# Second expert layer of two batches as three bf16 products, with the halves made by ScalarE and GpSimd

### Which function is being tuned?

```python
# stage 0: mixture of 8 experts, top 2 of them per token
h = norm_over_tokens(norm(x)) * gamma(subject) + beta(subject)
gates = renormalised_top2(softmax(h @ router_w))            # combine [tokens, 8]
hid = relu(einsum('nd,edf->nef', h, exp_w1) + exp_b1)       # 8 experts, 512 hidden
eout = einsum('nef,efd->ned', hid, exp_w2) + exp_b2         # the second expert layer
x = x + einsum('ned,ne->nd', eout, combine)
# stage 1: one step of a finite-difference scheme in both axes, then max(., 0)
# stage 2: adaptive norm, attention of 16 heads with bias and mask, feed-forward 128-512-128
# stage 3: adapter 128-32-128 with an expert matrix picked per batch, last norm
```

### What does the change do?

- Groups 1 and 2 (batches 2 and 3) compute the second layer as `hi*w_hi + hi*w_lo + lo*w_hi` in bf16. ScalarE rounds `exp_w2` (`split2`) and the hidden rows (`high`) to bf16, GpSimd makes the remainders (`low2`, `lows`). Group 0 stays in fp32.
- Of the eight low halves of the first layer's weights VectorE makes two and GpSimd six (`split`).
- ScalarE takes the copies of the gates, of the head selector and all copies of the selected heads.
- Three of the norms are written as scalar_tensor_tensor.
- The load of the ids moves from SyncE's queue to ScalarE's, and some tiles share memory with others, with waits for that.
- All four orders are new.

```diff
+HALVES_RING, HALVED = 4, 1
+LOW_DVE = 2
...
+def halved(t, e):
+    return (t - HALVED) * E + e
...
+        w2_parts = sb("w2_parts", [128, 2, E, FF], BF16)
+        halves = sb("halves", [128, HALVES_RING, 2, 512], BF16)
+        qk = sb("qk", [128, 2, UH, B * S], BF16)    # chosen_w now lies in qk
-        pT, cT = sb("pT", [128, PT_RING, 512]), sb("cT", [128, 2, 512])
+        pT = w_in[:, 1, E - PT_RING:E, :]
+        after = w2_parts[...]                       # cT, cx, cxT and ff_tanh lie in it
...
 # GpSimd
+            def split(e):
+                pool.wait_ge(s["w1_hi"], e + 1)
+                pool.tensor_tensor(w_parts[:, 1, e, :], w_in[:, 0, e, :], w_parts[:, 0, e, :], ALU.subtract).then_inc(s["w1_rest"], 1)
+            def low2(e):
+                pool.wait_ge(s["w2_hi"], e + 1)
+                pool.tensor_tensor(w2_parts[:, 1, e, :], w_in[:, 1, e, :], w2_parts[:, 0, e, :], ALU.subtract).then_inc(s["w2_lo"], 1)
+            def lows(t, e):
+                k, m = halved(t, e), step_of(t, e, 0)
+                pool.wait_ge(s["hid_hi"], k + 1)
+                if k >= HALVES_RING:
+                    pool.wait_ge(s["y_mm"], E * HALVED + k - HALVES_RING + 1)
+                pool.tensor_tensor(halves[:, k % HALVES_RING, 1, :], hid[:, m % HID_RING, :], halves[:, k % HALVES_RING, 0, :], ALU.subtract).then_inc(s["hid_lo"], 1)
 # VectorE
                 for b in batches(t):
-                    last = dve.tensor_scalar(dst[:, b, :], src[:, b, :], mean_var[k][:, b, 0:1], rstd[k][:, b:b + 1], ALU.subtract, ALU.mult)
+                    last = dve.scalar_tensor_tensor(dst[:, b, :], src[:, b, :], mean_var[k][:, b, 0:1], rstd[k][:, b:b + 1].to_broadcast([128, D]), ALU.subtract, ALU.mult)
...
-            def gateT_copy(t): ...                  # these three go to ScalarE
-            def selectors(): ...
-            def sel(t, k): ...
 # ScalarE
+            def split2(e):
+                act.wait_ge(in_w[1][e // 2], 16)
+                act.activation(w2_parts[:, 0, e, :], w_in[:, 1, e, :], ACT.Copy).then_inc(s["w2_hi"], 1)
+            def high(t, e):
+                k = halved(t, e)
+                act.wait_ge(s["relu"], step_of(t, e, STEPS[t]))
+                if k >= HALVES_RING:
+                    act.wait_ge(s["y_mm"], E * HALVED + k - HALVES_RING + 1)
+                m = step_of(t, e, 0)
+                act.activation(halves[:, k % HALVES_RING, 0, :], hid[:, m % HID_RING, :], ACT.Copy).then_inc(s["hid_hi"], 1)
...
 # TensorE, in second(t, e)
+                if t >= HALVED:
+                    pe.wait_ge(s["hid_hi"], halved(t, e) + 1)
+                    for c in range(FC):
+                        hi, part = halves[:, at, 0, c * S:(c + 1) * S], slice(c * D, (c + 1) * D)
+                        pe.matmul(to, hi, w2_parts[:, 0, e, part], start=(c == 0), stop=False)
+                        pe.matmul(to, hi, w2_parts[:, 1, e, part], start=False, stop=False)
+                    pe.wait_ge(s["hid_lo"], halved(t, e) + 1)
+                    for c in range(FC):
+                        last = pe.matmul(to, halves[:, at, 1, c * S:(c + 1) * S], w2_parts[:, 0, e, c * D:(c + 1) * D], start=False, stop=(c == FC - 1))
+                    last.then_inc(s["y_mm"], 1)
+                    return
 # orders: the middle of GpSimd's list, before and after
-        mask.5 mask.6 root2.0 products.1 mask.7 mask.8 mask.9 mask.10 mask.11 mask.12 mask.13 root2.1 shift.0 shift.1 shift.2 mask.14 shift.3
+        split.6 low2.3 low2.4 low2.5 low2.6 low2.7 split.7 adapter mask.0 mask.1 mask.2 mask.3 mask.4 lows.1.0 lows.1.1 products.0 lows.1.2 lows.1.3
+        lows.1.4 mask.5 mask.6 root2.0 lows.1.5 lows.1.6 lows.1.7 mask.7 mask.8 lows.2.0 mask.9 products.1 lows.2.1 mask.10 lows.2.2 lows.2.3
+        mask.11 shift.0 root2.1 lows.2.4 lows.2.5 shift.1 lows.2.6 lows.2.7 shift.2 shift.3 shift.4 products.2 mask.12 shift.5 shift.6 residual.0
 # VectorE's list: the mask stands after weigh.0.3 and before weigh.0.4 (before the change, after weigh.0.5)
```

More of the change, by code:

```diff
@@ L78 @@
     "pe": """
[L79 to L98, removed]
-    "act": """
[L100 to L106, removed]
@@ L107 @@
-    "dve": """
[L108 to L118, removed]
@@ L119 @@
-    "pool": """
-        pads.1 constants.0 constants.1 root0.0 root1.0 pads.0 root0.1 adapter root0.2 root1.1 root1.2 mask.0 mask.1 products.0 mask.2 mask.3 mask.4
-        mask.5 mask.6 root2.0 products.1 mask.7 mask.8 mask.9 mask.10 mask.11 mask.12 mask.13 root2.1 shift.0 shift.1 shift.2 mask.14 shift.3
-        shift.4 shift.5 shift.6 products.2 shift.7 root2.2 shift.8 residual.0 mask.15 shift.9 residual.1 residual.2 shift.10 shift.11 shift.12
-        shift.13 shift.14 shift.15 root3.0 root3.1 root3.2 root3.3 root4.0 root4.1 root4.2 root4.3""",
+        warm.77 warm.36 warm.31 warm.97 warm.85 warm.111 warm.86 warm.34 warm.70 warm.38 warm.80 warm.107 warm.82 warm.106 warm.71 warm.78 warm.54
@@ new lines @@
+        warm.18 warm.102 warm.1 warm.84 warm.76 warm.92 warm.30 warm.79 warm.60 warm.108 warm.20 warm.62 warm.53 warm.99 warm.50 warm.0 warm.64
+        warm.68 warm.28 warm.12 warm.88 warm.83 warm.87 warm.94 warm.5 warm.46 warm.103 warm.66 warm.104 warm.32 warm.67 warm.19 warm.33 warm.44
+        warm.27 warm.41 joined embed warm.37 warm.49 warm.25 warm.24 warm.65 warm.59 warm.52 warm.11 hyper1 warm.63 norm0.0 warm.90 warm.14 warm.21
+        warm.35 warm.7 warm.9 style1 warm.69 warm.26 warm.51 warm.29 warm.96 warm.43 warm.105 warm.2 warm.110 warm.8 warm.101 warm.17 style2 warm.89
@@ new lines @@
+        warm.45 warm.58 warm.47 warm.22 warm.10 warm.57 warm.3 warm.16 warm.95 warm.98 warm.72 warm.23 warm.109 warm.4 warm.93 warm.61 warm.40
+        warm.15 warm.56 warm.55 warm.73 warm.39 warm.74 warm.42 warm.13 warm.112 warm.100 warm.75 warm.81 warm.48 warm.91 warm.6 first.0.0.0
+        first.0.0.1 logits.0 first.0.1.0 first.0.1.1 second.0.0 first.0.2.0 first.0.2.1 norm0.1 norm0.2 gateT.0 second.0.1 bias2.0 first.0.3.0
+        first.0.3.1 second.0.2 logits.1 first.0.4.0 first.0.4.1 second.0.3 first.0.5.0 first.0.5.1 second.0.4 gateT.1 first.0.6.0 logits.2 bias2.1
@@ new lines @@
+        first.0.6.1 first.0.7.0 second.0.5 first.0.7.1 first.1.0.0 second.0.6 first.1.1.0 first.1.2.0 second.0.7 gateT.2 first.1.3.0 l1a.0
+        second.1.0 first.1.4.0 second.1.1 first.1.5.0 l1b.0 l1c.0 ada l1d.0 first.1.6.0 first.1.7.0 second.1.2 second.1.3 first.2.0.0 first.2.1.0
+        second.1.4 second.1.5 first.2.2.0 cond_x.0 bias2.2 second.1.6 second.1.7 project.0.0 project.0.1 first.2.3.0 vee.0 sel.0.0 sel.0.1 l1a.1
+        second.2.0 second.2.1 scores.0 scores.1 l1b.1 first.2.4.0 first.2.5.0 l1c.1 l1d.1 scores.2 scores.3 first.2.6.0 first.2.7.0 second.2.2
@@ new lines @@
+        second.2.3 scores.4 probsT.0 cond_x.1 second.2.4 second.2.5 probsT.1 scores.5 project.1.0 project.1.1 second.2.6 second.2.7 vee.1 probsT.2
+        scores.6 scores.7 sel.1.0 l1a.2 probsT.3 sel.1.1 l1b.2 probsT.4 l1c.2 l1d.2 values.0 values.1 values.2 values.3 scores.8 scores.9 probsT.5
+        probsT.6 ctx.0 scores.10 cond_x.2 probsT.7 project.2.0 project.2.1 scores.11 cxT.0 probsT.8 sel.2.0 sel.2.1 vee.2 values.4 values.5 values.6
+        values.7 scores.12 scores.13 fold ctx.1 probsT.9 probsT.10 scores.14 scores.15 cxT.1 probsT.11 values.8 values.9 values.10 values.11 xb.0
@@ new lines @@
+        xb.2 x2.0 probsT.12 ctx.2 probsT.13 xb.1 x2.1 cxT.2 probsT.14 probsT.15 x2.2 values.12 values.13 values.14 values.15 norm3.0 norm3.1 ffb.3
+        xb.3 ctx.3 ffn1.0 norm3.2 cxT.3 ffn1.1 x2.3 ffn1.2 ffn2.0 ffn2.1 norm3.3 ffn2.2 x3T.0 x3T.1 ffn1.3 down.0 down.1 x3T.2 x2T.3 up.0 up.1
+        ffn2.3 down.2 down.3 x4.3 up.2 up.3""",
+    "act": """
+        joined embed split.0 split.1 softplus selectors split2.0 first.0.0.0 first.0.0.1 gates.0 split.2 first.0.1.0 first.0.1.1 split.3 split2.1
+        split2.2 split2.3 first.0.2.0 gateT.0 first.0.2.1 split.4 split.5 split.6 first.0.3.0 first.0.3.1 first.0.4.0 first.0.4.1 split2.4 split2.5
+        gates.1 split2.6 split2.7 split.7 first.0.5.0 first.0.5.1 gateT.1 first.0.6.0 first.0.6.1 first.0.7.0 gates.2 tables.0 angles first.0.7.1
+        first.1.0.0 first.1.1.0 high.1.0 high.1.1 first.1.2.0 gateT.2 first.1.3.0 high.1.2 first.1.4.0 high.1.3 high.1.4 first.1.5.0 high.1.5
+        first.1.6.0 first.1.7.0 high.1.6 high.1.7 first.2.0.0 high.2.0 first.2.1.0 first.2.2.0 high.2.1 high_qk.0.0 high_qk.0.1 first.2.3.0 sel.0.0
+        sel.0.1 high.2.2 high.2.3 tables.1 first.2.4.0 first.2.5.0 high.2.4 first.2.6.0 high.2.5 high.2.6 first.2.7.0 high.2.7 probsT.0 high_qk.1.0
+        high_qk.1.1 probsT.1 probsT.2 probsT.3 sel.1.0 sel.1.1 probsT.4 ctx.0 probsT.5 probsT.6 probsT.7 high_qk.2.0 high_qk.2.1 cxT.0 sel.2.0
+        sel.2.1 ctx.1 probsT.8 probsT.9 probsT.10 cxT.1 probsT.11 ctx.2 probsT.12 probsT.13 cxT.2 probsT.14 probsT.15 fold ctx.3 norm3.0 norm3.1
+        tables.2 ffn1.0 cxT.3 norm3.2 ffn1.1 ffn1.2 norm3.3 x3T.0 x3T.1 ffn1.3 down.0 down.1 x3T.2 x3T.3 down.2 down.3""",
```

(120 more changed lines are left out.)

9 lines of the change are left out of this document (4 added, 5 removed).

### What did one profiled run look like?

How to read it: one execution, slowest core, us unless ns; L and a number is a source line. 1 busy time by engine, 2 the same in 40 slices (tenths; PEclk the granted TensorE clock), 3 DMA queues, 4 the chain that set the end, 5 groups by cost and what they waited for, 6 DMA issues and landing times.

```text
span 120.3 us, 3339 instructions; the slowest of 8 cores (119.5 to 120.3 us)
## 1 busy us (share of the span) xinstructions
PE 111.1 (92%) x1201; PEld 100.8 (84%) x1201; DVE 99.2 (82%) x333; ACT 64.7 (54%) x172; POOL 58.1 (48%) x69
## 2 busy tenths in 40 slices
...
GB/s 21 154 268 297 302 260 311 320 278 248 286 263 285 298 121 8 0 0 0 0 5 0 0 5 0 3 3 5 0 0 5 0 3 0 5 0 0 5 22 65
DMA packets 10176, 11.57 MB, mean 96 GB/s; under 512 B 1360, under 2 KB 6800, under 8 KB 10032
## 3 DMA queue, kind: packets, MB, share of 16 engines
...
## 4 chain that ended last, share of the span: by engine, by line
PE 31%; DVE 15%; issue 5%; ACT 3%; DVEq 0%; ACTq 0%
PE bank L1181 5%; PE bank L1081 5%; DVE mx L749 3%; PE bank L1195 3%; DVE w_in L741 3%; PE bank L1129 2%; PE bank L1171 2%; PE bank L1263 2%; PE bank L1150 2%; PE bank L1151 1%; DVE st L531 1%; PE bank L1202 1%; DVE w_in L789 1%; ACT L843 1%; DVE mean_var L534 1%
## 5 line engine op out<-in xcount | busy, mean ns | idle before, releaser
L873 ACT ACTIVATE hid<-bank,cols 128x128 f32<-128x128 f32 (+1 forms) x96 | 30.5, 407 | 22.7 <-PE bank L1069 17.3
L1081 PE MATMUL bank<-w_in,hid 128*128 128x128 f32 x256 | 32.0, 278 | 0.5 <-DVE x L657 0.4
L1081 PEld LDWEIGHTS bank<-w_in,hid 128*128 128x128 f32 x256 | 30.0, 192 | 1.2 <-issue 1.0
L383 POOL TENSOR_TENSOR rstd<-var_eps,minus_half 128x1 f32<-128x1 f32 (+1 forms) x17 | 11.3, 667 | 36.5 <-DVE var_eps L537 20.6
L395 POOL TENSOR_TENSOR bias<-bias,mask_f 128x512 f32<-128x512 f32 x16 | 20.7, 1325 | 6.7 <-DVE mask_f L673 6.7
L1067 PE MATMUL bank<-hs_hi,w_parts 128*128 128x128 bf16 (+1 forms) x86 | 18.2, 238 | 0.0
L1069 PE MATMUL bank<-hs_lo,w_parts 128*128 128x128 bf16 (+1 forms) x86 | 18.2, 238 | 0.0
L1068 PE MATMUL bank<-hs_hi,w_parts 128*128 128x128 bf16 (+1 forms) x86 | 18.2, 238 | 0.0
L421 POOL TENSOR_TENSOR w_in<-w_in,mx 128x512 f32<-128x512 f32 x16 | 16.4, 1042 | 3.7 <-DVE mx L749 3.7
L895 ACT ACTIVATE pT<-bank 128x512 f32<-128x512 f32 x16 | 9.4, 599 | 8.2 <-PE bank L1181 6.9
L657 DVE SCALAR_TENSOR_TENSOR x<-bank,gate,x 128x128 f32<-128x128 f32 x32 | 10.3, 343 | 2.3 <-PE bank L1081 1.3
...
## 6 DMA issues: line engine op xcount, KB each, us to landing
...
```

The costliest lines, as they stand in the source:

```text
L383: pool.tensor_tensor(rstd[k][:, at], var_eps[k][:, at], minus_half[:, at], ALU.pow).then_inc(s[f"rstd{k}"], 1)
L873: last = act.activation(hid[:, m % HID_RING, at], banks[HIDDEN[m % 2]][:, at], ACT.Relu, bias=col("exp_b1", e * FC + PER_BANK[t] * p + c))
L1081: last = pe.matmul(tiles_of(Y, t, e % TOGETHER[t] * N[t])[:, b, :], hid[:, m % HID_RING, c0:c0 + S], w_in[:, 1, e, c * D:(c + 1) * D], sta ...
```

### How long did it take before?

| what | before |
|---|---|
| time, median of 3 runs | 122.33 us (122.27 to 122.51) |
| profiled execution: its time, and its slowest core's span | 122.24 us, 120.3 us |
| spans of the 8 cores | 119.5 to 120.3 us |
| granted TensorE clock, mean | 0.989 to 0.998 |
| TensorE busy | 111.1 us, 92% |
| VectorE busy | 99.2 us, 82% |
| ScalarE busy | 64.7 us, 54% |
| GpSimd busy | 58.1 us, 48% |
| DMA | 11.57 MB, in the first 42 us |

### What was expected?

The prediction took TensorE to bound the stretch from 60 to 75 us: 122.3 - 3.4 (bf16 products) + 0.7 (costs) = 119.6 us, range 117.6 to 122.4 us.

### Did it help?

Slower: a run takes 13.9% more time than it did.

| what | before | after |
|---|---|---|
| time, median of 4 runs | 122.3 us (122.14 to 122.51) | 139.15 us (137.87 to 139.52) |
| ratio, 95% interval | | 1.1387 (1.1345 to 1.1428) |
| profiled execution: its time and its slowest core's span | 122.24 us, 120.3 us | 137.87 us, 136.1 us |
| spans of the 8 cores | 119.5 to 120.3 us | 129.9 to 136.1 us |
| granted TensorE clock, mean | 0.989 to 0.998 | 0.925 to 0.964 |

A forecast was written before the change was run, and what follows sets the result against it.

The forecast's parts named there:

- term for the costs: Work moved to ScalarE and GpSimd: late low halves, late shifts and copies were put at 0.7 us in all.
- TensorE bounds the stretch: From 60 to 75 us TensorE, busy 14.91 of 15 us, sets the pace; bf16 products for sixteen experts save 3.4 us.
- price of the products: Second expert layer, batches 2 and 3: twelve bf16 products take 0.68 us per expert, replacing eight fp32 passes in 0.89 us.
- Masks can move ahead: GpSimd idled 6.7 us ahead of the masks; the new orders widen the mask earlier, so mask additions can run sooner.
- VectorE gives up 4 us: Copies and weight splits leave VectorE, about 4 us in the full stretch, beside TensorE's saving and not added to the sum.
- before the full stretch: Ahead of 60 to 75 us, GpSimd gets fourteen weight differences.
- The strongest way to slower: Masks stay; eight low halves (8.3 us) overfill GpSimd at 60 to 75 us by 5.8 us; kernel ends at 124.7 us.

### Why was the prediction wrong?

The main cause of the measured 139.15 us is that five of GpSimd's mask additions now run back to back beside VectorE's gate step. VectorE's instructions with two SBUF inputs wait for GpSimd's; one of eight columns took 6.37 us where it takes 0.17 us alone. TensorE waited 5.3 us for the weighing that stood behind, and came out of it at half clock. Leaving out these five additions brought 139.15 down to 130.65 us, while leaving out five others later brought nothing (139.82 us). The second cause is the rearranged start: put back, in a kernel without the five additions and with VectorE's angle steps a place later, it brought 130.84 down to 126.89 us. The prediction failed in its term for the costs: it put everything that moved at 0.7 us and gave the moved masks no price at all. The sum's claims, point by point:

- **"TensorE bounds the stretch" failed, for 3.1 of its 3.4 us.** The sum took 3.4 us off the time for bf16 products in the second expert layer. That TensorE sets the pace was read from its 14.91 of 15 busy us, but a TensorE whose passes follow VectorE's results can be busy and still not set the pace. With only the twelve bf16 products per expert put into the kernel before, on stand-in data, the time went from 122.54 to 122.21 us, not down by 3.4. From 60 to 75 us VectorE's busy time stayed (13.83 and 13.84 us), and TensorE's fell by 0.87 us: the saving became waiting.
- **The price of the products was right.** An expert's second layer was put at 0.68 us; in the changed kernel the products begin at 61.31 us and the next layer at 61.98 us:

```profile
61.31 0.22 PE L1141 MATMUL bank<-w_parts,halves 128*128 128x128 bf16 x1
...
61.76 0.39 PE L1145 MATMUL bank<-w_parts,halves 128*128 128x128 bf16 x4
61.98 0.22 PE L1123 MATMUL bank<-hs_hi,w_parts 128*128 128x128 bf16 x1
```

- **"Masks can move ahead", counted as an escape at no cost, was the main fault.** They did: five ran in one piece from 43.55 to 49.70 us. The prediction asked only whether GpSimd has room, never what runs on VectorE beside them. The kernel before had the answer in its trace, the same VectorE instruction beside an idle GpSimd and beside the masks:

```profile
35.88 0.67 DVE L494 TENSOR_TENSOR chosen_w<-expert_w,picks 32x512 f32<-32x512 f32 x1
...
45.64 1.79 DVE L494 TENSOR_TENSOR chosen_w<-expert_w,picks 32x512 f32<-32x512 f32 x1
```

```profile
45.61 6.73 POOL L395 TENSOR_TENSOR bias<-bias,mask_f 128x512 f32<-128x512 f32 x5
```

- **"VectorE gives up 4 us" failed.** The selector copies were counted as twelve and are eight in the trace (1.2 us in all). VectorE's busy time rose by 6.2 us, since the waiting is recorded inside its instructions. Beside GpSimd's weight differences, angle steps of four columns took 1.12 and 1.08 us. The norm of the attention input, rewritten with a second input in SBUF, went from 542 to 956 ns on average. That the rewriting did it is not shown: in the old form, too, one of the four took 1.15 us beside GpSimd's subtractions. The norm of the tokens at the start of the kernel took 348 ns in the new form and 342 ns in the old one:

```profile
L543 DVE TENSOR_SCALAR hs<-f,mean_var,rstd 128x128 f32<-128x128 f32 x4 | 2.1, 542 | 0.2 <-POOL rstd L383 0.2
L577 DVE SCALAR_TENSOR_TENSOR hs<-f,mean_var,rstd 128x128 f32<-128x128 f32 x4 | 3.7, 956 | 0.2 <-POOL rstd L396 0.2
L577 DVE SCALAR_TENSOR_TENSOR xn<-x,mean_var,rstd 128x128 f32<-128x128 f32 x4 | 1.2, 348 | 0.5 <-POOL rstd L396 0.5
```

- **The costs, put at 0.7 us, were mis-sized and put in the wrong place.** The sixteen low halves on GpSimd were priced at 1.04 us each and took 1.17 us. The weight differences "before the full stretch" were given no price at all; with the bf16 layer undone, and the masks still in one piece, the changed kernel takes 133.48 us, so making and using the halves costs 5.7 us net. Profiled, that kernel starts its grid step 6.5 us earlier (56.26 against 62.81 us) and is 2.0 us slower behind it; 2.1 of the 6.5 us are a shorter pause beside the masks.

```profile
L449 POOL TENSOR_TENSOR halves<-hid,halves 128x512 bf16<-128x512 f32 x16 | 18.4, 1171 | 9.7 <-ACT halves L889 9.7
L455 POOL TENSOR_TENSOR w_in<-w_in,mx 128x512 f32<-128x512 f32 x16 | 16.4, 1043 | 0.4 <-DVE mx L762 0.2
```

- **The strongest way to slower named GpSimd but not the mechanism.** It foresaw that GpSimd would run over by 5.8 us in a full stretch if the masks did not move ahead. GpSimd did become full (15.00 of 15 us from 75 to 90 and from 90 to 105), and leaving out five mask additions (6.3 us) between 85 and 111 us changed nothing.
- **The start was not looked at.** The new orders put the step `joined` behind 53 of TensorE's warm-up products and ahead of `embed`, and the id load went to another queue; with all of it put back the time fell by 4 us.
- **The range** (117.6 to 122.4 us) held only ways in which the work is done at the same prices; it had no room for an instruction whose price depends on its neighbour.
